# Keeping the float32 remainder of a bf16 split in PSUM instead of SBUF, in a Mamba stage

## What was changed

The tile `m_rest` in SBUF goes; the remainder (float32, 96 x 72) is written to the bank of PSUM that holds the result of `bc_proj`, in 72 columns behind it. The three instructions that write or read it keep their shapes and their places. The wait of `taps` on the previous step's `split2` becomes one on `split4`, since `taps` writes to the same bank. No call moves on any engine.

```diff
-                rest = sb(st, "m_rest", [3 * BCR, W])
...
                     if s:
-                        dve.wait_ge(sem["split2"], s)
+                        dve.wait_ge(sem["split4"], s)
...
+                def rest_at():
+                    return ps[:3 * BCR, CONV_BANK, JW + W:JW + 2 * W]
+
                 def split(dve, s):
...
                     dve.tensor_copy(first[:, :], made).then_inc(sem["split1"], 1)
                     dve.wait_ge(sem["split1"], s + 1)
-                    dve.scalar_tensor_tensor(rest[:, :], first[:, :], rest_of[:, 0:1], made, ALU.mult, ALU.add).then_inc(sem["split2"], 1)
+                    dve.scalar_tensor_tensor(rest_at(), first[:, :], rest_of[:, 0:1], made, ALU.mult, ALU.add).then_inc(sem["split2"], 1)
                     dve.wait_ge(sem["split2"], s + 1)
-                    dve.tensor_copy(second[:, :], rest[:, :]).then_inc(sem["split3"], 1)
+                    dve.tensor_copy(second[:, :], rest_at()).then_inc(sem["split3"], 1)
                     dve.wait_ge(sem["split3"], s + 1)
                     if s >= 2:
                         dve.wait_ge(sem["filled"], FILLS * (s - 1))
-                    dve.scalar_tensor_tensor(parts[:, s % 2, :], second[:, :], rest_of[:, 1:2], rest[:, :], ALU.mult,
+                    dve.scalar_tensor_tensor(parts[:, s % 2, :], second[:, :], rest_of[:, 1:2], rest_at(), ALU.mult,
                                              ALU.add).then_inc(sem["split4"], 1)
```

## The program it belongs to

```python
def selective_scan(u, dt, A, Bm, Cm, Dp):
    def step(h, inp):
        u_t, dt_t, B_t, C_t = inp
        dA = jnp.exp(dt_t[:, :, None] * A)
        h = dA * h + (dt_t * u_t)[:, :, None] * B_t[:, None, :]
        y = jnp.einsum('bin,bn->bi', h, C_t)
        return (h, y)
    ...
def mamba_layer(x, p):
    ...
    u = jax.nn.silu(causal_conv(u, cw, cb))
    proj = jnp.einsum('bli,ci->blc', u, xp_w)
    dt_r, Bm, Cm = (proj[..., :R], proj[..., R:R + N], proj[..., R + N:])
    dt = jax.nn.softplus(jnp.einsum('blr,ir->bli', dt_r, dtw) + dtb)
    ...
```

## Where the time went without the edit

| what | value |
|---|---|
| time, median of three runs | 979.43 us |
| the profiled execution's own time | 984.49 us |
| its span (slowest core, core 1) | 982.7 us |
| spans of the 8 cores | 966.8 to 982.7 us |
| granted TensorE clock, mean of core 1 | 0.762 |
| 500 to 600 us, busy: PE / DVE / ACT / POOL | 85.89 / 95.78 / 71.96 / 59.22 us |
| 700 to 800 us, busy: PE / DVE / ACT / POOL | 86.94 / 95.94 / 72.59 / 59.88 us |

### Its profile

One profiled execution on the slowest core, in us unless ns is written; L12 is line 12 of the kernel. 1 busy time (PEld: TensorE's weight loads), 2 busy tenths in 40 slices (PEclk: granted clock), 3 DMA queues, 4 the chain that ended last, 5 costly groups with the idle time before them and its releaser, 6 DMA issues. The chain is left out here.

```text
span 982.7 us, 16999 instructions; the slowest of 8 cores (966.8 to 982.7 us)
## 1 busy us (share of the span) xinstructions
PE 789.2 (80%) x5386; PEld 684.0 (70%) x5386; DVE 718.2 (73%) x1709; ACT 551.9 (56%) x1722; POOL 402.6 (41%) x409
## 2 busy tenths in 40 slices
PE   4865768767668888888888888888887888888866
PEld 3655657656667777777777777768776777777745
DVE  2353324231167899999999999998999989999931
ACT  3132231223455567776677766777667776677621
POOL 1000000010034455556555655565655656555630
PEclk7756857555657788788888888987889878888865
DMA  8203223300000111011110110201112011000010
GB/s 200 68 1 113 67 52 107 102 1 1 1 0 1 26 34 59 1 58 30 31 59 1 59 30 30 59 2 58 27 34 59 1 59 29 31 1 1 1 35 5
DMA packets 17841, 37.67 MB, mean 38 GB/s; under 512 B 4471, under 2 KB 11920, under 8 KB 17528
## 3 DMA queue, kind: packets, MB, share of 16 engines
q1 hardware_dynamic: 17752, 36.59, 13.4%
HBM read 36.47 MB, written 0.11 MB: 37 GB/s over the span
## 5 line engine op out<-in xcount | busy, mean ns | idle before, releaser
L1758 POOL TENSOR_TENSOR m_hid<-m_hid,m_rows 128x432 f32<-128x432 f32 x256 | 279.8, 1098 | 268.2 <-DVE m_hid L1771 216.4
L1792 PE MATMUL ps<-m_hid,ident 128*128 128x216 f32 x1024 | 307.6, 441 | 1.8 <-POOL m_hid L1758 1.7
L1771 DVE TENSOR_TENSOR_SCAN m_hid<-m_decay,ps 128x432 f32<-128x432 f32 x256 | 261.2, 1041 | 0.8 <-ACT m_decay L1707 0.6
L1792 PEld LDWEIGHTS ps<-m_hid,ident 128*128 128x128 f32 x1024 | 220.3, 239 | 7.0 <-POOL m_hid L1758 2.8
L1707 ACT ACTIVATE m_decay<-m_dt,m_a_neg 128x70 f32<-128x70 f32 x768 | 196.8, 340 | 0.0
L1749 DVE TENSOR_TENSOR ps<-m_dtu,ps 128x432 f32<-128x432 f32 x256 | 150.8, 601 | 1.1
L1720 POOL TENSOR_TENSOR m_exponent<-m_dt,m_a_neg 128x432 f32<-128x432 f32 x128 | 116.4, 919 | 18.4 <-DVE m_dt L1654 18.4
L1679 PE MATMUL ps<-m_parts,m_pick 96*128 96x72 bf16 x1024 | 81.2, 225 | 43.4 <-DVE m_parts L1615 35.3
L1679 PEld LDWEIGHTS ps<-m_parts,m_pick 96*128 96x128 bf16 x1024 | 68.5, 118 | 66.2 <-DVE m_parts L1615 39.7
L1526 ACT ACTIVATE m_eu<-m_eu 128x216 f32<-128x216 f32 x32 | 12.3, 383 | 108.5 <-DVE m_eu L1517 108.5
L1732 ACT ACTIVATE m_decay<-m_exponent 128x420 f32<-128x420 f32 x128 | 69.0, 539 | 4.1 <-POOL m_exponent L1720 4.0
(11 more groups left out here) (279 smaller groups left out, 1171.8 us busy)
## 6 DMA issues: line engine op xcount, KB each, us to landing
m_w_in<-in_m_w_in SPq DMA_DIRECT2D x16, 576.0 KB
m_w_scan<-in_m_w_scan SPq DMA_DIRECT2D x16, 313.5 KB
m_w_mid<-in_m_w_mid SPq DMA_DIRECT2D x16, 223.5 KB
m_diag_d<-in_m_diag_d SPq DMA_DIRECT2D x16, 192.0 KB
moe_w<-in_moe_w SPq DMA_DIRECT2D x2, 1344.0 KB, 10.7
f_w<-in_f_w SPq DMA_DIRECT2D x4, 576.0 KB, 7.3
m_w_dt<-in_m_w_dt SPq DMA_DIRECT2D x16, 73.5 KB
f_w<-in_f_w SPq DMA_DIRECT2D x2, 384.0 KB
```

The lines of the kernel that those rows point to most:

```text
L1758: pool.tensor_tensor(mine, mine, spread(rows[:, s % 2, unit, :]), ALU.mult).then_inc(sem["pool_read"], 1)
L1771: dve.tensor_tensor_scan(unit_of(hid, s, unit).rearrange("p n j t -> p (n j t)"), unit_of(decay, s, unit).rearrange("p n j t -> p (n j t)" ...
L1792: last = pe.matmul(ps[:, Y_BANK, :JW], ident[:, :], hid[:, s % 2, n, :, :].rearrange("p j t -> p (j t)"), start=False, stop=unit == SUM_OR ...
```

## A guess before measuring

The prediction took VectorE to bound the kernel in the Mamba stage. From 979.4 us it took 1.5 us of direct gain and 6 us through TensorE, giving 972 us, 8 times in 10 between 962 and 978 us.

## Measured

Change in run time: +13.7%.

The changed kernel takes 1111.2 us (median of four runs, 1107.89 to 1119.56), the kernel before 979.26 us beside it: a ratio of 1.1365, 95% interval 1.1293 to 1.1437. It is 13.6% slower, and every core is: in the profiled execution their spans run from 1096.8 to 1106.2 us.

What follows compares the result with a forecast made beforehand.

Steps and rivals of the forecast that it cites:

- VectorE bounds the stage: Mamba stage: VectorE bounds the kernel, busy about 96 of every 100 us.
- The cast falls from 911 to about 204 ns: Split's cast of the remainder, read from PSUM: about 204 ns, taking 0.71 us off VectorE per step, 22.6 us in all.
- Most of that turns into a wait for ScalarE's half exponential, and 1.5 us in all are left: At series_dt, VectorE arrives 0.7 us earlier and waits about 0.6 us; direct gain 0 to 3 us, likeliest 1.5.
- TensorE, started 0.7 us earlier, brings 6 us through gate: Fill 0 and the sums behind it move up 0.7 us, shortening gate's 9.8 us of waits; 6 us gained.
- The cap of 0.45 us per step: Limit on the gain through gate: fill 2 needs ScalarE's copy of rows, so at most about 0.45 us per step.
- The way to the other side: series_dt already held by the exponential, TensorE moved up only waits later: time stays at 979 us; chance of within 0.3%, 0.18.
- the chance of slower: Whole kernel: chance that the change makes it slower, put at 0.04, against 0.78 for faster by over 0.3%.

Runs made afterwards that it cites:

- the shorter pad: Changed kernel plus one extra VectorE copy, 96 x 504, from PSUM to an unused tile, between the split's second cast and last term: 990.44 us, ratio 1.0101.
- the hold: Changed kernel with one more wait: fill 0 on TensorE also waits for ScalarE's half exponential; VectorE keeps the fast cast: 991.13 us, ratio 1.0131.

## Looking back

### Why the prediction was wrong

I had forecast 972 us, a gain of 7 us; the measured 1111.2 us are 132 us the other way.

**The main cause.** Ending VectorE's split 0.7 us sooner let TensorE do the first matmuls that spread the B and C rows, and a sum of states, early, so that its idle time came later in the step, and with it, in most steps, the fall of its granted clock to 1.2 GHz. The low clock then lay on the output and input projections and the sums, where TensorE bounds the step (input projection 2.81 instead of 1.53 us). In 12 of 30 steps it stayed for 20 us on end. 20 of 30 steps took 26.5 or 27.1 us, where the kernel before took 20.42 us as a rule, and the stage's mean granted clock fell from about 0.85 to 0.67. With the split padded on VectorE until it ended where it used to, the remainder still in PSUM, the kernel took 978.2 us, a ratio of 1.0001 to the kernel before. With only TensorE's first spreading held back to where it used to start, it took 991.1 us. With five matmuls that nobody reads put into TensorE's idle time, it took 994.7 us, and 20 of 30 steps took 19.72 us.

**VectorE bounds the stage.** True of the kernel before (96 of 100 us busy), and no longer of the changed one (77 of 100): the bound moved to TensorE at half clock.

**The cast falls from 911 to about 204 ns.** Right; 228 ns, 0.68 us saved per step.

**Most of that turns into a wait for ScalarE's half exponential, and 1.5 us in all are left.** Right: the new wait was 16.3 us in 30 steps, at most 0.6 us in one. The shortest steps, in which the low clock cost nothing, took 19.72 us with the quick cast (one such step in the changed kernel too) and 19.77 us with the slow one, which makes 1.6 us in 32 steps.

**TensorE, started 0.7 us earlier, brings 6 us through gate**, VectorE's product that needs the last sum. This is the step that failed. Its two halves were seen: TensorE's wait for the split fell from 35.3 to 13.2 us, gate's wait from 9.8 to 1.1 us. But the durations of the matmuls were carried over as if fixed. They were 1.79 us in some places and 0.97 us in others for the same sum of states, and the trace of the kernel before showed that the slow ones came right behind the idle stretch that the change would shorten. Gate's own wait came from there: 0.55 us in each of the 17 steps of 20.42 us, where the low clock covered all the sums, and none in the 7 steps of 19.77 us, where it was over sooner. (The cap of 0.45 us per step is 0.50 us by the two rows it is read from, 600.79 and 601.29 us; nothing hangs on it.) VectorE's three waits behind the projections grew from 14.4 to 147.5 us, which is about the loss (147.5 - 14.4 = 133.1 us, with the new wait for ScalarE, 16.3 us, more, less 21.4 us of cast and 8.7 us of gate, makes 119.3 us of 132 in the 30 steps looked at).

**The way to the other side was priced at 979 us.** It had only a gain that comes to nothing. A loss needed the clock as a quantity that the change can move; the chance of slower, 0.04, came from leaving it out.

**My first account was too simple too.** I took one idle stretch of 2.0 us ahead of the third spreading to bring the fall. With the second spreading held back, that stretch was cut into 0.94 and 0.90 us, and the kernel still took 1100.5 us with the fall at the same place.

**Open.** Which pattern of work and idle time brings a fall, and why a low stretch lasts 3 us in one step and 20 us in another, isn't settled by these runs. With the shorter pad, the split's end 0.19 us too early, the kernel took 12 us more than the kernel before, but only its slowest cores did: the quickest took 966.5 us, against 966.8 us for the quickest there; the difference lies in how many steps have the low clock on the projections, four on the slowest core; why those is not known. The falls were placed by the timelines of single executions. That the split's earlier end moves the low clock onto the heavy matmuls is shown by the hold and the pads; by what rule it does is not.

### What to carry to other kernels

Where TensorE's granted clock moves between its two levels within a step, note where in the step the low stretches lie. If they lie where TensorE has time to spare, they cost little or nothing, and anything that moves its idle time, a shortened instruction on another engine too, can put them on the heavy matmuls; a gain of 0.7 us off the path cost 13.6% here. Before the gain of a quicker instruction is counted, find the next wait behind it; before an earlier start of TensorE is counted as gain, look at what the slack that it uses up had been hiding. When a change like this one is slow, pad the shortened instruction to its old length: if the old time comes back, the place of the data is not at fault.

### What the runs showed of the hardware

- The same 128x216 float32 matmuls (4 instructions) took 0.97 us at a granted clock of 1.00 and 1.79 us at 0.50; 12 of 96x72 took 1.53 and 2.81 us. The low level followed idle stretches of TensorE of 1.1 us (the kernel before), 2.0 us and even 0.46 us (the changed one), while 1.26 us of idle time ahead of the skip matmuls left the clock at 1.00 (the kernel before, 622.5 to 623.8 us); so the length of the last idle stretch doesn't tell by itself. Not every fall came in idle time or right behind it: in the kernel before one came at 556.1 us, 1.1 us into a busy stretch. And the low level could stay through 20 us in which TensorE was busy for 97% (19.74 of 20.30 us). The Trainium skill, page "TensorE: Matmul & The Clock Gate", section "HAM oscillation — how this bites in real kernels", tells of a kernel whose matmuls start cold after each wait for a transfer. The trace agrees in part: most falls here followed waits, though for other engines, and not each wait brought one.
- More work can cost less: five extra matmuls per step, 1.28 us of TensorE, in its idle stretch took the changed kernel from 1111 to 995 us.
- VectorE's second cast, its input in SBUF, ran until GpSimd's instruction beside it had ended, in 31 of 32 steps (0.05 us after it): 900 ns. So did a scalar_tensor_tensor with two SBUF inputs in its place (0.09 us after it): 936 ns. With no instruction of GpSimd beside them they took 194 and 229 ns. With its input in PSUM the cast took 228 ns in every one of 32 steps (228 to 229), GpSimd busy beside it or not. The Trainium skill, page "GPSIMD Engine Reference", section "1. Specifications", says that GpSimd shares its SBUF interfaces with VectorE, with contention for instructions of VectorE in a 2-port mode or with two SBUF inputs. The scalar_tensor_tensor agrees with it; whether the cast, with one input, ran in such a mode no run here shows.
